# Layer 1: probabilities times v as three f32r passes on high and low parts, and squares summed by ScalarE's accumulators

**Profile.** How to read it: one execution, slowest core, us unless ns; L and a number is a source line. 1 busy time by engine, 2 the same in 40 slices (tenths; PEclk the granted TensorE clock), 3 DMA queues, 4 the chain that set the end, 5 groups by cost and what they waited for, 6 DMA issues and landing times.

```text
span 1426.1 us, 32227 instructions
## 1 busy us (share of the span) xinstructions
PE 1383.6 (97%) x9061; PEld 1242.6 (87%) x9061; DVE 1144.5 (80%) x3133; ACT 896.8 (63%) x2461; POOL 407.5 (29%) x507
## 2 busy tenths in 40 slices
PE   5999999999999999999999999999999999999997
PEld 4888888888888888788889999999999998998886
DVE  6877766766766766989899888888888888888778
ACT  4656655655655656666566666666666665667974
POOL 3434333333333333555531111111111111111455
PEclk9999999999999999999999999999999999999999
DMA  4121111111111111222244444444444444442002
GB/s 148 55 78 60 66 68 52 64 68 51 64 69 51 63 69 59 82 74 81 87 122 132 132 132 133 132 132 132 133 132 132 131 132 124 124 121 67 12 30 67
DMA packets 77557, 130.54 MB, mean 92 GB/s; under 512 B 10928, under 2 KB 17360, under 8 KB 77520
## 3 DMA queue, kind: packets, MB, share of 16 engines
q1 hardware_dynamic: 77376, 130.00, 29.8%
q10 hardware_dynamic: 144, 0.07, 0.0%
HBM read 26.22 MB, written 4.19 MB: 21 GB/s over the span
## 4 chain that ended last, share of the span: by engine, by line
PE 87%; ACT 4%; DVE 3%; issue 3%; DMA 1%; POOL 1%; SPq 0%; ACTq 0%; DVEq 0%; POOLq 0%
PE ps_proj L1752 23%; PE ps_proj L1719 12%; PE ps_y L1841 12%; PE ps_o L1828 8%; PE ps_s L1801 7%; PE ps_tr L1815 7%; PE ps_o L1830 6%; PE ps_s L1797 6%; PE ps_tr L1769 4%; PE ps_proj L1883 1%; DMA y<-in_weights 1%; PE ps_s L1855 1%; ACT xT_full L669 1%; ACT scratch L681 0%; ACT probs L634 0%
## 5 line engine op out<-in xcount | busy, mean ns | idle before, releaser
L1073 DVE TENSOR_SCALAR probs<-probs,inv_sum 128x256 f32<-128x256 f32 (+1 forms) x512 | 168.1, 371 | 9.1
L634 ACT ACTIVATE probs<-probs,neg_max 128x128 f32<-128x128 f32 (+1 forms) x256 | 114.1, 452 | 93.2 <-DVE neg_max L1062 93.2
L1841 PE MATMUL ps_y<-w_high,oT_high 128*128 128x256 f32 (+1 forms) x512 | 155.7, 304 | 2.3 <-DVE oT_low L1085 1.8
L1828 PE MATMUL ps_o<-probsT,v 128*128 128x256 f32 x512 | 153.7, 382 | 3.9 <-ACT probsT L614 2.7
L1719 PE MATMUL ps_proj<-xq_high,w_high 128*128 128x256 f32 x512 | 156.9, 306 | 0.0
L398 POOL CAST w_high<-w_stage (+1 forms) x64 | 39.1, 611 | 403.4 <-DMA w_stage<-in_weights 403.4
L1719 PE MATMUL ps_proj<-xq_low,w_high 128*128 128x256 f32 x512 | 144.8, 283 | 0.0
L1719 PE MATMUL ps_proj<-xq_high,w_low 128*128 128x256 f32 x512 | 144.6, 282 | 0.0
L1841 PE MATMUL ps_y<-w_low,oT_high 128*128 128x256 f32 (+1 forms) x512 | 143.7, 281 | 0.0
L1841 PE MATMUL ps_y<-w_high,oT_low 128*128 128x256 f32 (+1 forms) x512 | 143.6, 280 | 0.0
L428 POOL TENSOR_TENSOR meansq<-sumsq,eps_sum 128x4 f32<-128x4 f32 x128 | 28.0, 219 | 390.6 <-DVE sumsq L1015 390.6
(11 more groups left out here) (219 smaller groups left out, 4299.5 us busy)
## 6 DMA issues: line engine op xcount, KB each, us to landing
w_stage<-in_weights SPq DMA_DIRECT2D x64, 256.0 KB, 2.6
scratch<-rot_a SPq DMA_DIRECT2D x128, 128.0 KB, 2.3
base_sum<-rot_b SPq DMA_DIRECT2D x128, 128.0 KB, 2.3
xq_high<-xT_high SPq DMA_DIRECT2D x63, 256.0 KB, 2.3
xq_low<-xT_low SPq DMA_DIRECT2D x63, 256.0 KB, 2.4
xv_high<-xT_high SPq DMA_DIRECT2D x63, 256.0 KB, 2.3
xv_low<-xT_low SPq DMA_DIRECT2D x63, 256.0 KB, 2.4
res<-in_x SPq DMA_DIRECT2D x14, 256.0 KB, 2.7
```

The source lines that it names most:

```text
L634: last = act.activation(probs[:, h, t, 0:n], src, ACT.Exp, scale=1.0 if layer == 0 else -1.0, bias=neg_max[:, h, t:t + 1], accum_out=row_s ...
L1073: last = dve.tensor_scalar(probs[:, h, t, 0:n], probs[:, h, t, 0:n], inv_sum[:, h, t:t + 1], None, ALU.mult)
L1828: pe.matmul(ps_o[:, base:base + T], v[:, 0, h * D:(h + 1) * D], probsT[:, h % 2, 0], start=True, stop=(layer == 1))
L1841: last = pe.matmul(ps_y[:, t * E:(t + 1) * E], oT_part[a][:, h, t * P:(t + 1) * P], w_cols(base, 6 + h // 2, (h % 2) * E, E, w), start=(h ...
```

**Old kernel.**

| | before |
| --- | --- |
| median of 3 runs | 1426.9 us (1426.31 to 1427.41) |
| the profiled execution: its own time, and its span | 1427.93 us, 1426.1 us |
| TensorE matmuls, busy | 1383.6 us (97% of the span) |
| VectorE, busy | 1144.5 us (80%) |
| ScalarE, busy | 896.8 us (63%) |
| GpSimd, busy | 407.5 us (29%) |
| TensorE's share of the chain that ended last | 87% |
| granted TensorE clock, mean | 0.994 of full speed |

**Reference program.**

```python
def _L0_attn_ref(x, wq, wk, wv, wo, q_scale, k_scale):
    q = jnp.einsum('bse,ehd->bshd', x, wq)
    k = jnp.einsum('bse,ehd->bshd', x, wk)
    v = jnp.einsum('bse,ehd->bshd', x, wv)
    qn = rms_norm(q, q_scale)      # x * rsqrt(mean(x*x, -1) + 1e-6) * scale
    kn = rms_norm(k, k_scale)
    scores = jnp.einsum('bqhd,bkhd->bhqk', qn, kn)
    attn = jax.nn.softmax(scores, axis=-1)
    out = jnp.einsum('bhqk,bkhd->bqhd', attn, v)
    return jnp.einsum('bqhd,hde->bqe', out, wo)
...
x = x + _layernorm(_L0_attn_ref(_layernorm(x), ...))
x = x + _layernorm(_L0_ffn_ref(_layernorm(x), ...))   # causal attention with rope, then experts
```

**Modification.** In units 0 to 24 of layer 1, probabilities times v becomes six f32r matmuls for each head, over high and low parts. ScalarE's copies of the transposed probabilities and of v now write high parts, and VectorE subtracts these for the low parts (two copies of 128 x 512 for v and four for the probabilities in a unit). In the same units the squares of q and k are four activations with an accumulator for each tile, one for each head, and VectorE's reduction goes. The orders of the steps change on TensorE, VectorE, ScalarE and, in the prologue units, GpSimd. Unit 24 has an order of its own on ScalarE and VectorE (`unit_1_handover`), which leaves v of unit 25 as f32; units 25 to 31 and layer 2 are as before. The prologue's orders and the first units are left out of the diff here, but for GpSimd's; they change in the same way.

```diff
+FIRST_SQ = LAG + 1
...
+        v_at = nc.sbuf_base
         v = sb("v", [NT, GW])
         probs = sb("probs", [GH, NT, T])
         neg_max = sb("neg_max", [GH, NT])
         row_sum = sb("row_sum", [GH, NT])
         inv_sum = sb("inv_sum", [GH, NT])
+        probsT_at = nc.sbuf_base
         probsT = sb("probsT", [2, NT, T])
+        v_low = sb("v_low", [NT, GW], F32R)
...
+        v_part = [nc.alloc_sbuf_tensor_at("v_high", [P, NT, GW], F32R, offset=v_at), v_low]
+        probsT_part = [nc.alloc_sbuf_tensor_at("probsT_high", [P, 2, NT, T], F32R, offset=probsT_at),
+                       nc.alloc_sbuf_tensor_at("probsT_low", [P, 2, NT, T], F32R, offset=base_sum_at)]
...
                 rms_power(V, 0)
-                split_high(U)
                 ln_power(ln)
                 rms_power(V, 1)
                 rms_power(V, 2)
+                split_high(U)
+                rms_power(V, 3)
                 xT_low(n, b)
-                rms_power(V, 3)
                 split_low(U)
...
+            def high_probsT(U, h):
+                act.wait_ge(tr_done, transposes_before(U, 0) + 5 + h)
+                if h < 2:
+                    act.wait_ge(pv_done, 4 * U)
+                else:
+                    act.wait_ge(pv_done, 4 * U + h - 1)
+                act.activation(probsT_part[0][:, h % 2].rearrange("p k q -> p (k q)"), ps_tr[h % 2][:], ACT.Copy).then_inc(probsT_high_done, 1)
+
+            def high_v(U, t, V):
+                act.wait_ge(proj_done, 6 * V + 5 + t)
+                if t == 0:
+                    act.wait_ge(pv_done, 4 * U + 4)
+                act.activation(v_part[0][:, t], ps_proj[t][:], ACT.Copy).then_inc(v_high_done, 1)
+
+            def square_sums(V, i):
+
+                act.wait_ge(proj_done, 6 * V + i + 1)
+                act.wait_ge(sumsq_done, 4 * V + (i - 1 if i >= 2 else 0))
+                src = ps_first[i] if isinstance(V, int) and V == 0 else ps_proj[i % 2]
+                for h in range(GH):
+                    last = act.activation(scratch[:, i % 2, h * D:(h + 1) * D], src[:, h * D:(h + 1) * D], ACT.Square,
+                                          accum_out=sumsq[:, i, h:h + 1])
+                last.then_inc(sumsq_done, 1)
...
                 V = U + 1
                 copy_qkT(U, 0)
                 copy_qkT(U, 1)
-                square(V, 0)
+                square_sums(V, 0)
                 copy_qkT(U, 2)
                 copy_qkT(U, 3)
                 exp_head(U, 0, 0)
-                square(V, 1)
+                square_sums(V, 1)
                 exp_head(U, 1, 0)
-                copy_probsT(U, 0, 0)
-                square(V, 2)
-                copy_probsT(U, 1, 0)
+                square_sums(V, 2)
+                high_probsT(U, 0)
+                high_probsT(U, 1)
                 exp_head(U, 2, 0)
                 exp_head(U, 3, 0)
                 o_high(U, 0, 0)
-                square(V, 3)
-                copy_probsT(U, 2, 0)
-                copy_probsT(U, 3, 0)
+                high_probsT(U, 2)
+                square_sums(V, 3)
+                high_probsT(U, 3)
+                o_high(U, 1, 0)
+                high_v(U, 0, V)
+                high_v(U, 1, V)
...
-            with act.Fori(NB - PRE, LAG) as U:
+            with act.Fori(NB - PRE, LAG - 1) as U:
                 unit_1(U)
+            unit_1_handover(LAG - 1)
...
+            def low_probsT(U, h):
+                dve.wait_ge(probsT_high_done, 4 * U + h + 1)
+                high, low = (x[:, h % 2].rearrange("p k q -> p (k q)") for x in probsT_part)
+                dve.tensor_tensor(low, ps_tr[h % 2][:], high.bitcast(F32), ALU.subtract).then_inc(probsT_copied, 1)
+
+            def low_v(V, t):
+                dve.wait_ge(v_high_done, 2 * V + t + 1)
+                src = ps_first[4 + t] if isinstance(V, int) and V == 0 else ps_proj[t]
+                dve.tensor_tensor(v_part[1][:, t], src[:], v_part[0][:, t].bitcast(F32), ALU.subtract).then_inc(v_copied, 1)
+
             def sum_squares(V, i):
-                dve.wait_ge(sq_done, 4 * V + i + 1)
+                dve.wait_ge(sq_done, 4 * (V - FIRST_SQ) + i + 1)
...
                 V = U + 1
                 low_qkT(U, 0)
                 low_qkT(U, 1)
-                sum_squares(V, 0)
+                row_max(U, 0, 0)
                 low_qkT(U, 2)
-                row_max(U, 0, 0)
-                low_qkT(U, 3)
-                scale_qk(V, 0)
-                row_max(U, 1, 0)
-                normalise(U, 0, 0)
-                sum_squares(V, 1)
-                normalise(U, 1, 0)
-                row_max(U, 2, 0)
-                scale_qk(V, 1)
-                sum_squares(V, 2)
-                row_max(U, 3, 0)
-                normalise(U, 2, 0)
-                scale_qk(V, 2)
-                normalise(U, 3, 0)
-                o_low(U, 0, 0)
-                sum_squares(V, 3)
-                scale_qk(V, 3)
-                o_low(U, 1, 0)
-                add_y(U)
...
                 low_qkT(U, 3)
                 scale_qk(V, 0)
                 row_max(U, 1, 0)
                 normalise(U, 0, 0)
                 row_max(U, 2, 0)
                 normalise(U, 1, 0)
-                sum_squares(V, 1)
+                scale_qk(V, 1)
+                row_max(U, 3, 0)
+                low_probsT(U, 0)
+                low_probsT(U, 1)
+                normalise(U, 2, 0)
+                scale_qk(V, 2)
+                normalise(U, 3, 0)
+                o_low(U, 0, 0)
+                low_probsT(U, 2)
+                low_probsT(U, 3)
+                scale_qk(V, 3)
+                o_low(U, 1, 0)
+                low_v(V, 0)
+                low_v(V, 1)
+                add_y(U)
...
+            def probs_v_split(U, h):
+
+                pe.wait_ge(probsT_copied, 4 * U + h + 1)
+                if h == 0:
+                    pe.wait_ge(v_copied, 2 * U + 2)
+                    pe.wait_ge(o_low_done, 2 * U)
+                if h == 2:
+                    pe.wait_ge(o_low_done, 2 * U + 1)
+                n = 0
+                for k in range(NT):
+                    for a, w in PASSES:
+                        last = pe.matmul(ps_o[:, (h % 2) * T:(h % 2 + 1) * T], v_part[a][:, k, h * D:(h + 1) * D], probsT_part[w][:, h % 2, k],
+                                         start=(n == 0), stop=(n == 5))
+                        n += 1
+                last.then_inc(pv_done, 1)
 
             def out_project(U, h, base):
                 if h == 0:
...
                 transpose_qk(U, 2)
                 scores(U, 0, 0, (xT_copied, xT_count))
                 transpose_qk(U, 3)
+                project(V, 1, nl, w_v)
                 scores(U, 1, 0)
-                project(V, 1, nl, w_v)
                 scores(U, 2, 0)
                 project(V, 2, nl, w_v)
                 transpose_probs(U, 0, 0)
                 scores(U, 3, 0)
                 transpose_probs(U, 1, 0)
-                probs_v(U, 0, 0)
                 project(V, 3, nl, w_v)
-                probs_v(U, 1, 0)
+                probs_v_split(U, 0)
+                probs_v_split(U, 1)
                 transpose_probs(U, 2, 0)
                 project(V, 4, nl, w_v)
                 transpose_probs(U, 3, 0)
-                probs_v(U, 2, 0)
                 out_project(U, 0, w_u)
-                probs_v(U, 3, 0)
+                probs_v_split(U, 2)
+                probs_v_split(U, 3)
                 out_project(U, 1, w_u)
                 project(V, 5, nl, w_v)
                 out_project(U, 2, w_u)
...
```

More of the change, by code:

```diff
@@ L118, in build @@
         gate_1 = [sb(f"gate_1{i}", [NB * NT]) for i in range(3)]
+        base_sum_at = nc.sbuf_base
         base_sum = sb("base_sum", [2, NT, E])
+        v_part = [nc.alloc_sbuf_tensor_at("v_high", [P, NT, GW], F32R, offset=v_at), v_low]
+        probsT_part = [nc.alloc_sbuf_tensor_at("probsT_high", [P, 2, NT, T], F32R, offset=probsT_at),
+                       nc.alloc_sbuf_tensor_at("probsT_low", [P, 2, NT, T], F32R, offset=base_sum_at)]
         beats = sb("beats", [NB * NT, NX, NX])
@@ L175, in build @@
         qk_ready = sem("qk_ready")
+        v_high_done = sem("v_high_done")
         v_copied = sem("v_copied")
@@ L184, in build @@
         probs_done = sem("probs_done")
+        probsT_high_done = sem("probsT_high_done")
         probsT_copied = sem("probsT_copied")
@@ L752, in unit_1, with unit_1_handover @@
                 o_high(U, 0, 0)
-                square(V, 3)
-                copy_probsT(U, 2, 0)
-                copy_probsT(U, 3, 0)
+                high_probsT(U, 2)
[4 more added lines that the diff above has]
+                high_v(U, 1, V)
+            def unit_1_handover(U):
+                V = U + 1
+                copy_qkT(U, 0)
+                copy_qkT(U, 1)
+                copy_qkT(U, 2)
+                square_sums(V, 0)
+                copy_qkT(U, 3)
+                exp_head(U, 0, 0)
+                square_sums(V, 1)
+                exp_head(U, 1, 0)
```

(105 more changed lines are left out.)

**Effect.** Change in run time: +0.35%.

The change made the kernel slower: 1431.8 us median (1429.3 to 1436.3, 8 runs) against 1427.1 us (1426.3 to 1427.8, 8 runs), a ratio of 1.0035 with a 95% interval of 1.0024 to 1.0047. The forecast was 1412.5 us. The execution that was profiled is the longest of the eight: 1436.3 us, with a span of 1434.4 us and a mean granted clock of 0.989. The other seven took 1429.3 to 1434.1 us at 0.991 to 0.995, so what this trace loses is more than the median shows.

What follows compares the result with a forecast made beforehand. The prediction took TensorE to bound layer 1. From 1426.9 us it took 15.5 us for cheaper passes and added 1 us (late inputs 2 us, which reordering may win back), giving about 1412.5 us, range 1405 to 1420.

Steps and rivals of the forecast that it cites:

- late inputs: Layer 1, units with the new passes: TensorE's inputs arriving late may cost 0.1 us a unit, 2 us in all.
- 15.5 us less TensorE work, all on the path: Layer 1, units 0 to 24: six f32r passes save 0.62 us a unit, all of it shortening the kernel while TensorE stays fed.
- The price of the work: TensorE, each head: six passes take 0.71 us against 0.87 us for the f32 product, saving 0.155 us.
- The four squares of ScalarE fit, and reordering may win back: ScalarE, same units: accumulating squares 0.34 us apart add 3.4 us a unit and still fit; new orders may recover late-input cost.
- The way to be slower that was named: Units 0 to 24: longer squares delay q/k copies, subtractions queue, TensorE waits 0.9 us each; about 1434 us; slower 0.07.

**Why the prediction was wrong.**

**The main cause.** The kernel got 4.7 us slower because TensorE waited for weights in five prologue units. The change put ScalarE's copy of the transposed x at the end of the unit: in one such unit ScalarE began the high part of x 7.1 us before the end of the unit in the kernel before, and 0.3 us before it in the kernel after. GpSimd takes its work in order and has, in both kernels, the low part of x ahead of the low part of the next unit's weights, so these now came 2.5 us after TensorE needed them. TensorE waited five times, 12.4 us in all in the profiled execution, and ran at half clock for 3.4 to 6.8 us at each wait. Swapping only those two GpSimd steps in the changed kernel took it from 1431.8 to 1416.9 us, and a prologue unit from 25.7 to 21.9 us. Moving ScalarE's copy back to the middle of the unit removed the waits for the weights as well (1422.1 us). The moves that the change makes among GpSimd's steps, put alone into the old kernel, changed nothing (1426.5 against 1426.7 us). So the loss takes both the copy that moved on ScalarE and the order on GpSimd, and that order was there before.

**The step that failed.** The prediction took 15.5 us off TensorE's path and priced late inputs at 0.1 us a unit, which the new orders might win back. That price was the step that failed. In the five prologue units the late weights cost 3.8 us each in the profiled execution, and 14.8 us in all by the swap. With the weights first the kernel was still 4.4 us above the forecast of 1412.5 us, since the passes brought 10.1 us at most instead of 15.5, and the rest of the change nothing.

The Trainium skill, "TensorE: Matmul & The Clock Gate", states in its section "Architectural detail: the array is 16× 32×32, not 1× 128×128", in the paragraph on engine queue depths, that GpSimd works strictly first in, first out, for each of its Q7 cores. The trace agrees: GpSimd stood idle for 7.17 us although the high part that the weights' subtraction reads had ended at 66.2 us, since the subtraction ahead of it had to wait. With the two swapped, the weights' subtraction began at 68.0 us, without a wait.

**What a wait costs beyond itself.** In the profiled execution a prologue unit got 3.8 us longer, and the wait was 2.5. Against the distances that its matmuls have elsewhere in the trace, unit 2 had 2.7 us at the wait and 1.5 us more in the stretch of half clock; less the saving of 0.6 us that is 3.6, and other small waits make up the rest. From 82 to 85 us the granted clock was 0.51 (1.2 of 2.4 GHz), and matmuls of 256 columns started 0.21 instead of 0.12 us apart. With the waits taken away by the swap, the clock stayed at 1.00 in these units. The same page of the Trainium skill, in its section "What's actually happening", says that a monitor sets TensorE's clock to one of two levels by how busy it has lately been; the two kernels agree, one with the waits and stretches at 0.50, the other with neither. How much of this other executions had is not shown: the profiled one was the longest of eight (1436.3 us, mean clock 0.989), and the other seven had mean clocks of 0.991 to 0.995, so they were at half clock for less time.

**"15.5 us less TensorE work, all on the path".** The price of the work was right: six passes start 0.12 us apart in the new trace too, 0.71 us a head, against 0.87 us for the f32 product. "All on the path" did not hold. A steady unit became 0.39 us shorter (21.40 to 21.01 us) and not 0.62. The matmuls of a unit, by their distances, add up to 20.94 us before and 20.32 us after, so the waits grew from 0.46 to 0.69 us. In the new steady unit TensorE waits 0.2 us for the low part of the last head's probabilities and 0.15 us ahead of the first projection of v, besides 0.2 us for the first scores. Those inputs come from chains through ScalarE and VectorE; that these do not shorten with TensorE's work is a reading of the trace, and was not tested. The allowance for late inputs, 0.1 us a unit, was 0.23 there. Putting the single f32 product back in the kernel with the weights first cost 0.3 us a steady unit and 10.1 us in all. In the two traces, which differ by 11.4 us, 9.6 lie in the 25 units with the passes and 1.7 in two units of layer 2 with the same code, so the passes save some 8 to 10 us of the 15.5 (an estimate).

**"The four squares of ScalarE fit, and reordering may win back".** The squares fit, and cheaper than estimated: 0.25 us apart instead of 0.34, 1.0 us a tile, with ScalarE busy for 70% of the stretch from 300 to 500 us. VectorE came to 76%. Neither was behind the loss: both loads stayed when the two GpSimd steps were swapped, and the loss went. The reordering won nothing back: with the f32 product in all the new orders, weights first, the kernel took 1427.0 us.

**The way to be slower that was named.** It gave 1434 us, and that this lies near the measured time is chance. Its mechanism was another: late q/k copies and queued subtractions in all 25 units, 0.9 us each. The trace shows the opposite spread: 20 units gained, and five lost 3.5 us each on average. GpSimd, 29% busy, was never looked at, though the change moved ScalarE's copy that feeds one of its steps. The prediction summed the load of the engines, and did not follow each moved step to its reader and to what stands behind that reader in its queue.

**What to carry to other kernels.**

When a diff moves a producer later in its engine's order, go to every consumer of it and ask what stands behind that consumer in its queue, on the idlest engine too: a step that waits blocks ready work that the critical engine needs. Check the few units that differ from the steady loop by themselves; here, in the profiled executions, five of 64 units lost 17.7 us and hid that 20 others gained 8.8 us. Count less TensorE work at its full price only where no input of it is already just in time; here a steady unit kept 0.3 us of 0.62.

**What the runs showed of the hardware.**

- In the profiled execution each of the five waits of TensorE (2.3 to 2.7 us) came with a stretch at half of the granted clock, 3.4 us long at four of them and 6.8 us at the fifth. In three the first projection after the wait already ran at half clock (its matmuls 0.43 us apart), in two the clock fell some 1.5 us after the wait (0.23 us apart until then). In the one unit that was worked out this cost 1.5 us more. Waits of 0.2 us in the steady units left the clock at 1.00.
- One f32 matmul of 256 columns costs 0.44 us in its two instructions, an f32r one 0.12 us, so three passes are 0.08 us cheaper than the single product (0.36 against 0.44). The Trainium skill, "FP8 and Floating Point Precision", section "TensorE Precision Notes", gives four passes for true f32; 0.44 over 0.12 is 3.7, near that.
- ScalarE's squares with an accumulator over 128 columns started 0.25 us apart, reading of the accumulator included, against 0.45 us for exponentials over 256.
